# Six whole items instead of four, and another placing of ScalarE's and VectorE's side work, in a CIN tower on eight cores

**Profiler page.** One profiled execution on the slowest core, in us unless ns is written; L12 is line 12 of the kernel. 1 busy time (PEld: TensorE's weight loads), 2 busy tenths in 40 slices (PEclk: granted clock), 3 DMA queues, 4 the chain that ended last, 5 costly groups with the idle time before them and its releaser, 6 DMA issues.

```text
span 279.1 us, 2780 instructions; the slowest of 8 cores (275.7 to 279.1 us)
## 1 busy us (share of the span) xinstructions
PE 257.4 (92%) x862; PEld 158.3 (57%) x862; DVE 223.0 (80%) x210; ACT 198.1 (71%) x257; POOL 215.7 (77%) x133
## 2 busy tenths in 40 slices
PE   0899498999999999999999999999999999998996
PEld 0343264567546655666466655665567546754674
DVE  0435857998989988998899889988998899958900
ACT  2332954999399948996699849984998499919523
POOL 4875598699889988999899989998899149932900
PEclk9999889999999999999999999999999999999999
DMA  6939279559704960398019920891169720000000
GB/s 140 266 64 220 52 183 204 113 96 264 148 16 105 247 146 7 60 257 188 10 20 232 219 46 16 225 237 32 20 175 221 174 78 0 2 0 1 0 0 2
DMA packets 14113, 31.31 MB, mean 112 GB/s; under 512 B 3377, under 2 KB 9090, under 8 KB 12050
## 3 DMA queue, kind: packets, MB, share of 16 engines
q1 hardware_dynamic: 9266, 27.88, 43.8%
q10 hardware_dynamic: 2784, 2.72, 3.6%
q0 software_dynamic: 2048, 0.53, 2.0%
HBM read 30.36 MB, written 0.75 MB: 111 GB/s over the span
## 4 chain that ended last, share of the span: by engine, by line
DVE 32%; PE 26%; ACT 16%; issue 14%; DMA 6%; POOL 6%; SPq 0%; DVEq 0%
DVE z_cut L727 10%; ACT z_hi L603 8%; DVE psum L727 7%; PE psum L431 6%; PE psum L437 6%; PE psum L448 6%; POOL emb L355 6%; DVE z_lo_D L735 5%; PE psum L438 5%; DVE z L694 5%; DMA emb<-table,index_sb 3%; DVE cin L740 3%; ACT psum L524 2%; DVE zsq_cut L700 2%; DMA x<-x_rows 2%
## 5 line engine op out<-in xcount | busy, mean ns | idle before, releaser
L366 POOL TENSOR_TENSOR z_lo_P<-z_cut,z_hi 128x1024 fp32r<-128x1024 f32 x64 | 152.3, 2407 | 31.0 <-ACT z_hi L603 27.0
L437 PE MATMUL psum<-z_hi,w_hi 128*128 128x512 f32 x192 | 81.7, 425 | 10.9 <-ACT z_hi L603 9.2
L524 ACT ACTIVATE psum<-psum,bias_sb 32x512 f32<-32x512 f32 (+1 forms) x96 | 62.1, 647 | 40.5 <-issue 23.7
L727 DVE TENSOR_TENSOR z_cut<-xrep,psum 128x1024 f32<-128x1024 f32 x64 | 76.3, 1214 | 4.1 <-ACT psum L524 4.1
L438 PE MATMUL psum<-z_hi,w_lo 128*128 128x512 f32 x192 | 76.7, 400 | 0.0
L355 POOL DMA_INDIRECT emb<-table,index_sb x64 | 62.9, 983 | 15.9 <-issue 14.9
L603 ACT ACTIVATE z_hi<-z_cut 128x1024 fp32r<-128x1024 f32 x64 | 66.7, 1055 | 3.0 <-DVE z_cut L727 2.3
L431 PE MATMUL psum<-z_whole,w_full 128*128 128x512 f32 x128 | 60.2, 592 | 0.3 <-DVE z_whole L727 0.3
L437 PEld LDWEIGHTS psum<-z_hi,w_hi 128*128 128x128 f32 x192 | 36.4, 189 | 38.6 <-ACT z_hi L603 24.4
L727 DVE TENSOR_TENSOR z_whole<-xrep,psum 128x1024 f32<-128x1024 f32 x32 | 38.9, 1215 | 14.0 <-issue 8.0
L448 PE MATMUL psum<-z_lo_P,w_hi 128*128 128x512 f32 x128 | 46.4, 443 | 0.0
(11 more groups left out here) (55 smaller groups left out, 115.8 us busy)
## 6 DMA issues: line engine op xcount, KB each, us to landing
xrep<-x_rows SPq DMA_DIRECT2D x64, 256.0 KB
z<-x_rows SPq DMA_DIRECT2D x14, 512.0 KB, 7.3
x<-x_rows SPq DMA_DIRECT2D x7, 256.0 KB, 5.6
xrep<-w_cut ACTq DMA_DIRECT2D x2, 768.0 KB
emb<-table,index_sb POOLq DMA_INDIRECT x64
w_full<-w_whole ACTq DMA_DIRECT2D x1, 512.0 KB
x_rows<-emb SPq DMA_DIRECT2D x8, 64.0 KB, 1.6
wt_sb<-wt SPq DMA_DIRECT2D x2, 256.0 KB, 13.2
```

What stands on the lines that cost most here:

```text
L366: pool.tensor_tensor(z_lo["P"][:, slot(b, it, "P", LOW_RING["P"]), :, :], z_cut[:, slot(b, it, "P", CUT_RING), :, :], z_hi[:, slot(b, it, ...
L437: pe.matmul(acc, w_hi[:, w, m, :], z_hi[:, z, m, :], start=(first and m == 0), stop=False)
L524: return act.activation(out_, in_, ACT.Relu, bias=b)
L727: dve.tensor_tensor(z, xrep[:, b % 2, 2 * (p % MATES):2 * (p % MATES) + 2, :], h.unsqueeze(1).broadcast_to([P, 2, TOK]), ALU.mult).then_in ...
```

**Old kernel.**

- median of three runs: 282.81 us
- profiled execution, its own time: 281.37 us
- its span, slowest core (core 1): 279.1 us
- spans of the eight cores: 275.7 to 279.1 us
- mean granted TensorE clock, core 1: 0.994
- TensorE matmuls busy (share of the span): 257.4 us (92%)
- VectorE busy: 223.0 us (80%)
- GpSimd busy: 215.7 us (77%)
- ScalarE busy: 198.1 us (71%)
- GpSimd low parts, 64: 152.3 us, 2407 ns each
- GpSimd gathers issued, 64: 62.9 us, 983 ns each
- ScalarE high parts, 96: 99.6 us, 1027 to 1055 ns each

**Reference program.**

```python
x0 = h = e                                  # (B, 32, 16)
for i in range(3):
    z = (x0[:, :, None, :] * h[:, None, :, :]).reshape(B, 32 * G, 16)   # G: 32, 64, 64
    y = relu(einsum('oc,bce->boe', W[i], z) + b[i])                     # 128 channels
    x_keep, h = (y[:, :64], y[:, 64:]) if i != 2 else (y, y)
    xs.append(x_keep)
z = sum(concatenate(xs, 1), axis=2)          # (B, 256)
h = relu(concatenate([z, dense_ctx], 1) @ W_top1 + b_top1)
y = relu(h @ W_top2 + b_top2) @ W_top3
```

**Change tried.** Items 10 and 14 (second half: positions 2 and 6) become F instead of P and D; the second half had F, P, P, D, P, P, D, F. Low passes follow their item's high passes by one item instead of two. Side work gets other places, and the quarter relus of layer 1's end get places of their own instead of standing in a row.

```diff
-KIND = ["PPDPPFDF" + "FPPDPPDF"] * STEPS
+KIND = ["PPDPPFDF" + "FPFDPPFF"] * STEPS
-PE_LOW_AFTER = {"D": 2, "P": 2}
-ACT_LAYER2 = 3
-ACT_SQ = 4
-ACT_X4 = 5
+PE_LOW_AFTER = {"D": 1, "P": 1}
+ACT_LAYER2 = 2
+ACT_SQ = 5
+ACT_X4 = 7
 ACT_LAYER1 = 7
-ACT_H0 = (12, 13)
-ACT_Y0 = 5
+ACT_H0 = (15, 15)
+ACT_Y0 = 3
 ACT_TURN = (-1, -1, 0, 1)
-ACT_Y1 = 10
-DVE_SQ = 5
-DVE_Z0 = (6, 7)
+ACT_TURN1 = (7, 7, 8, 9)
+ACT_Y1 = 15
+DVE_SQ = 6
+DVE_Z0 = (7, 7)
 DVE_SUM2 = 7
-DVE_SUM01 = 12
+DVE_SUM01 = 5
+DVE_LAST_SUM01 = 14
-GATHER_AT = (4, 5, 5, 6, 7, 7, 8, 8)
+GATHER_AT = (5, 6, 6, 7, 8, 9, 9, 10)
...
                 relu(h_same[HALF:P, :], acc1[0:HALF, :], bias_sb[0:HALF, 3:4]).then_inc(h1_ready, 1)
-                for q in range(QUADS):
-                    rows = slice(0, QUAD) if q % 2 else slice(QUAD, HALF)
-                    relu(h_turned[q * QUAD:(q + 1) * QUAD, :], acc1[rows, :], bias_sb[rows, 3:4]).then_inc(h1_turned, 1)
+
+            def turn_h1(q):
+
+                rows = slice(0, QUAD) if q % 2 else slice(QUAD, HALF)
+                relu(h_turned[q * QUAD:(q + 1) * QUAD, :], acc1[rows, :], bias_sb[rows, 3:4]).then_inc(h1_turned, 1)
...
                     if it == ACT_LAYER1:
                         end_layer1(b)
+                    for q, at in enumerate(ACT_TURN1):
+                        if it == at:
+                            turn_h1(q)
...
+            def sum_y01(n):
+                dve.wait_ge(y0_ready, n + 1)
+                dve.wait_ge(y1_ready, n + 1)
+                lane_sum(cin01, n, y01[:, n % 2, :], y01_summed)
...
-                    if it == DVE_SUM01:
-                        dve.wait_ge(y0_ready, b + 1)
-                        dve.wait_ge(y1_ready, b + 1)
-                        lane_sum(cin01, b, y01[:, b % 2, :], y01_summed)
+                    if it == DVE_SUM01 and b:
+                        sum_y01(b - 1)
+                    if it == DVE_LAST_SUM01 and b == STEPS - 1:
+                        sum_y01(b)
```

More of the change, by code:

```diff
@@ L646, in _ @@
                         high_part(b, it)
-                    if it in ACT_TURN:
-                        turn_h0(b, ACT_TURN.index(it))
+                    for q, at in enumerate(ACT_TURN):
+                        if it == at:
+                            turn_h0(b, q)
                     if it == ACT_LAYER2 and b:
@@ L656, in _ @@
                         end_layer1(b)
+                    for q, at in enumerate(ACT_TURN1):
+                        if it == at:
+                            turn_h1(q)
                     if it == ACT_Y1:
                         end_y1(b)
-                    if it in ACT_H0 and b + 1 < BLOCKS:
-                        end_h0(b + 1, ACT_H0.index(it))
+                    for half, at in enumerate(ACT_H0):
+                        if it == at and b + 1 < BLOCKS:
+                            end_h0(b + 1, half)
                     if it == ACT_Y0:
@@ L778, in _ @@
                         cut_squares(b + 1)
-                    if it in DVE_Z0 and b + 1 < BLOCKS:
-                        shift_products(b + 1, DVE_Z0.index(it))
+                    for part, at in enumerate(DVE_Z0):
+                        if it == at and b + 1 < BLOCKS:
+                            shift_products(b + 1, part)
                     if it == DVE_SUM2 and b:
                         sum_y2(b - 1)
-                    if it == DVE_SUM01:
-                        dve.wait_ge(y0_ready, b + 1)
-                        dve.wait_ge(y1_ready, b + 1)
-                        lane_sum(cin01, b, y01[:, b % 2, :], y01_summed)
+                    if it == DVE_SUM01 and b:
+                        sum_y01(b - 1)
+                    if it == DVE_LAST_SUM01 and b == STEPS - 1:
+                        sum_y01(b)
             sum_y2(BLOCKS - 1)
```

**Estimate beforehand.** TensorE was taken to set the pace, with waits: 1.7 us of waits gone less 0.64 us of added work gives 1.0 us a block, 6 us over six periods, plus 0.5; 282.8 - 6.5 = 276.3 us, range 271.5 to 281.5.

**Outcome.** Run time went down by 3.2%.

The changed kernel takes 272.52 us (median of five runs, 272.31 to 274.1) against 282.81 us. The ratio is 0.968, with a 95% interval of 0.9627 to 0.9733. The predicted time was 276.3 us, with a range of 271.5 to 281.5 us: faster, as forecast, and by more than the sum gave.

What follows compares the result with a forecast made beforehand.

Steps and rivals of the forecast that it cites:

- TensorE sets the pace: Whole block: TensorE sets the pace, but not alone; one block of 32 rows takes 29.22 us.
- each whole item costs it 1.72 - 1.40 = 0.32 us more: Items 10 and 14 on TensorE: 1.72 us whole against 1.40 us cut, adding 0.64 us of work to each block.
- the waits for high parts would mostly go: TensorE's waits, mostly for ScalarE's high parts: some 1.7 of about 2.6 us in a block would go.
- 2.6 us of waits in a block: TensorE's waits per block, about 2.6 us; 15.8 us of weight-load waits over 5.65 blocks gave 2.8, less a little for pitch.
- The last block and the end: First half block and last block, without gathers or layer 0: perhaps 0.5 us more saved.
- Low passes one item sooner bring nothing: Low passes one item sooner: no gain itself; GpSimd needs 2.4 us a part, neighbours make TensorE wait a few tenths.
- Spreading the relus lets high parts through sooner: Relus on ScalarE: spreading them lets high parts through sooner; no separate size given.
- Shift products fill VectorE's wait for layer 1's end: VectorE at layer 1's end: shift products and a sum (3 us) fill the 1.24 us it waited.
- GpSimd is not the limit: GpSimd, busy nearly the whole block elsewhere: not the limit, as 29.22 us holds where it idles 9.80 us without gathers.
- its strongest rival: TensorE waits about 1.4 us per block for GpSimd's fourth low part in a row; kernel about 284 us; no own chance.

**Why the prediction was right, and where its steps missed.**

**The main cause.** Before, TensorE had 27.33 us of work in a block of 29.22 us and waited for 1.89 us of it, mostly for ScalarE's high parts. After, it has 27.97 us of work in a block of 27.97 us: its passes, counted at their measured pitches, fill the block. The change adds 0.64 us of fp32 passes to a block and takes all 1.89 us of waits away, which is 1.25 us net; over six blocks 7.5 us, with up to 1.3 us more at the end. What takes the waits away is, in the one order that was tried (in another the shares differ, as told below): the two whole items alone, 0.43 us net (29.22 to 28.79; they end 1.07 us of waits and add 0.64 us of work); the new places on top, 0.55 us (to 28.24); low passes one item sooner on top of that, 0.27 us (to 27.97).

**The steps that held.** The prediction said that TensorE sets the pace with waits in between, that each whole item costs it 1.72 - 1.40 = 0.32 us more, and that the waits for high parts would mostly go. The count of passes gives the block after the change exactly. The Trainium skill ("FP8 and Floating Point Precision", TensorE Precision Notes) says that true FP32 takes four passes through the array. The traces have 0.86 us for an fp32 matmul against 0.233 us for an fp32r one, 3.7 times as long: close to four, and not quite.

**The step that was mis-sized.** The prediction took 2.6 us of waits in a block, from 15.8 us of weight-load waits over 5.65 blocks, expected 1.7 of them to go and left 0.9. There were only 1.89 us, and none is left. A weight load's wait is not TensorE's: behind an fp32 matmul the next load started 0.2 to 0.3 us late in the changed kernel, in blocks that are no longer than their passes. The two errors nearly cancel, which is luck (net 1.0 predicted, 1.25 measured). The last block and the end gave 1.3 us on five of the eight cores, where 0.5 was allowed.

**Low passes one item sooner bring nothing: wrong.** Put back to two items behind, a block takes 28.24 us, 0.27 us more. With the old lag TensorE comes to two high parts too soon (its weight loads wait 0.33 and 0.28 us for ScalarE); the sooner low pass fills that time.

**Spreading the relus lets high parts through sooner: wrong.** With the four quarter relus in a row again, in the changed kernel, a block takes 27.97 us, as with them spread. Three of four stood ahead of the first high part in either case.

**Shift products fill VectorE's wait for layer 1's end: not so.** VectorE's wait there is 1.6 us against 1.2 before. It is hidden behind layer 0 on TensorE.

**GpSimd is not the limit: right for its total, not for one part.** Before, the block was the same with 9.80 us of GpSimd's time idle. But the danger that the prediction named as its strongest rival, that TensorE one item behind waits for GpSimd's low parts, is real, and at another place than named: with the new places and item 10 cut, TensorE's weight load waits 2.17 us for item 10's low part, for which item 9's low part and then a gather stand first. Whole, item 10 has none.

**The parts do not add up singly.** Under the new places the block takes 30.51 us with both items cut, 30.49 with item 10 alone whole, 30.13 with item 14 alone whole, and 27.97 with both. With item 14 cut, the relus of layer 0's h behind item 15 wait for its late high part, and VectorE stands still for 2.03 us; with item 10 cut, TensorE waits 2.17 us for GpSimd. Either stall holds the block above 30 us while the other is taken away. Putting those relus back to items 12 and 13 with both items cut ends VectorE's stall and leaves 30.33 us, since GpSimd's is still there; with both whole it changes nothing (27.97 us). "ACT/DVE are strict FIFO", says the Trainium skill ("TensorE: Matmul & The Clock Gate", Architectural detail). The trace agrees: with item 14 cut, ScalarE idled 1.34 us for item 14's product, and the relus followed only after its high part.

**What stays open.** Which of the other moves (squares, shift products, sums, gathers, y and layer 2's relus) brings the 0.55 us was not tried singly. With only the two items whole VectorE idled 1.31 us for the squares, and ScalarE then 0.82 us for VectorE, with item 6's high part behind it, for which TensorE's matmuls waited about 0.3 us. In the changed kernel VectorE's idle time there is 0.2 us or less, and the copy that waits for VectorE stands behind item 6's high part. So that place accounts for one of the two waits in that trace; the other, about 0.5 us, has no move assigned to it. With low passes two items behind and both items cut, TensorE's load still waited 1.24 us for item 10's low part, so the old lag shortens that stall and does not end it; with item 14 whole this was not tried. Nor was the gather moved that stands before item 10's low part (0.95 us, 1.13 us with its gaps).

**What to carry to other kernels.**

Count the work of the engine that sets the pace in passes at the pitch that the trace shows, and set it against the length of a block: the difference is all that can be won, and it is surer than a sum of waits of weight loads, or than a busy time of 100%. Adding 0.64 us of work to that engine is worth while if it frees the slower helpers that it waits for. Where side work stands behind an item in an in-order engine, its place may be good only for certain kinds of that item, as here; change both together, and if one alone looks harmful, look for a second stall of about the same length before giving it up.

**What the runs showed that was not expected.**

From the third layer 0 on, blocks at the full granted clock repeat to within 0.1 us on all cores, whatever the first block did (from the first layer 0's squares to the second's took 21.15 to 25.36 us in the changed kernel), so a single traced block tells differences of 0.1 us that whole runs, which differ by up to 1.4% within one kernel, hide. A gather issue occupies GpSimd for 0.94 us and is followed by 0.27 to 0.30 us of idle time before the next.
